# Shared down and two chunks' attention weight products as float16 halves, small work on other engines, a new item order

## The chip, the core and the metric

One core of a Trainium2 chip. The metric is device time in microseconds, the median of several runs. The engines run side by side, each with its own queue of instructions in a fixed order, and wait for one another through semaphores: TensorE (PE, matrix products), VectorE (DVE), ScalarE (ACT), GpSimd (POOL) and SyncE (SP, which only issues DMAs).

## What is computed

A block with two halves over x of 4 x 512 x 128 (four batches, here called chunks). First a state-space-like "attention" with two convolutions and a gate, then a mixture of experts with 160 experts of which 8 are used for each token:

```python
mod = (silu(c) @ wmod).reshape(4, 6, 1, 128)      # sa, ca, ga, sb, cb, gb
ga = sign(ga) * max(|ga|, 0.25)                    # gb likewise
h = layernorm(x) * (1 + ca) + sa
x = x + ga * attention(h)
h = layernorm(x) * (1 + cb) + sb
x = x + gb * ffn(h)

def ffn(x):                                        # x: (2048, 128)
    probs = sigmoid(x @ router_w.T + expert_bias)
    top_w, top_idx = top_k(probs, 8)
    top_w = top_w / (sum(top_w) + 1e-9) * 2.5
    combine = scatter of top_w to (2048, 160)
    routed = sum over e of (silu(x @ w_gate[e].T) * combine[:, e]) @ w_down[e].T
    shared = silu(x @ w_gate_shared.T) @ w_down_shared.T
    return routed + shared
```

Every expert is computed for every token; the routing weight is zero where an expert is not used. In attention a gate is multiplied with y, and y is the sum of a product of a small-rank branch (called ya here) and a product of the 256 channels of silu(convolution) with a folded 256 x 256 matrix (yb).

## The kernel before

**The loop.** The experts are taken in 40 duos of two pairs for each chunk, 160 duos in all, numbered J. In duo J TensorE makes the up products of duo J (two halves, `up`) and the down products of duo J - 4. Each value is kept as a float16 high half and a float16 low half, so a product is three float16 products of 512 columns (`split`, L1162 to L1164): twelve for a duo. ScalarE evicts the up products with silu (L813) and rounds duo J - 2 to its high half (L832). VectorE multiplies with the routing weights (gm, L1133; L1129 in duos 0 and 1) and subtracts for the low half (lo, L1122). The routing weights go to DRAM as rows (`combine`, c_out) and come back broadcast over partitions (`c_all`, issued by SyncE three duos ahead). In duos 0 and 1 they are spread by transposes instead (c0, c1, L1372).

**Around the loop.** Attention of chunk 0 and most of chunk 1 runs ahead of duo 0 with the folding of the weights (setup). The attention of chunk c + 1, the end of chunk c - 1 and the routing of the next chunk are cut into items (val, mid, tap, z, gate, ya, yb, o, bn, xh, logit, prob, max, swap, cw and so on) that stand between the duos. The order is written out by hand: `walk` lists what comes ahead of duo 0, and the table `WITH[c][d]` what follows duo d of chunk c. Each engine walks the same list and takes from it what it has to do, so the lists give the order on each engine and not the times. The 20 weight pieces of the experts are also split here into halves, on ScalarE (split_hi, L691) and VectorE (split_lo, L957), some ahead of the loop and the rest in chunk 0; a piece's split_hi waits for the split_lo two pieces before it.

**What the change touches.**
- yb0, yb1 (L1308): for each of the two halves of the output two float32 products of 512 columns, `wb` (256 x 256, folded) by `s32`; gy0 and gy1 (L1059) wait for them, then o0 and o1 (L1318).
- The shared down product (L1407) once in a chunk, in duo 4 of it, `sdw` by `ss32` in float32; `ss32` is evicted by ss (L788) from the shared up product (shup). Only 64 of the 128 partitions carry values, the others are zero.
- Routing: prob on ScalarE; then on VectorE max (eight largest), swap (marks them), cw (L1105, takes the marked), the sum (L1107 to L1112). For chunk 0 VectorE then multiplies with 1/sum (L1116); for the others ScalarE does (norm, L801). cT transposes on TensorE, cT_sb evicts on ScalarE, c_out writes to DRAM on SyncE.
- Gate factors: `gate_gain` on VectorE (L863 to L870), four small dependent operations, once for chunk 0's rows on all partitions (setup 17) and once for all four rows on four partitions (setup 6, with the addition of one, L859). SyncE then copies rows 1 to 3 to DRAM (setup 20, L524), later broadcasts them to all partitions (setup 22, L527); hm (L1001) of chunk 1 is the first to read them. Between these two SyncE issues the four DMAs of zmv(0) (L555), which wait for zl(0) on VectorE.
- Pool does the powers for the norms: rstd (L619), rms (L622), rstd2 (L625).

Of the kernel before, what the change touches and what calls it, by code (L numbers as in the profile page):

```python
# [6 lines left out]
F16 = mybir.dt.float16  # L7
ALU = mybir.AluOpType
# [3 lines left out]
P = 128  # L12
B, L, D = 4, 512, 128
DI = 2 * D
# [19 lines left out]
CRING = 4  # L34
AHEAD = 3
# [30 lines left out]
for _n, _w in (("id", P), ("ones2", P), ("isym", L), ("esym", EDGE)):  # L66
# [13 lines left out]
        5: ((13, "split_hi"),),  # L80
        6: ((1, "o0"),),
# [3 lines left out]
        13: ((15, "split_hi"), (1, "bn"),),  # L85
        15: ((2, "low"), (2, "turn"), (1, "nb2"),),
        16: ((2, "hnT"),),
        17: ((2, "val0"), (1, "t2a"),),
        18: ((1, "t2b"),),
        19: ((1, "xh"), (1, "turn2"), (14, "split_lo"), (1, "xl"),),  # L90
        22: ((15, "split_lo"),),
        24: ((16, "split_hi"),),
        26: ((2, "mid0"), (16, "split_lo"),),
        27: ((17, "split_hi"),),
        29: ((1, "prob"), (2, "tap0:0"), (1, "logit"), (17, "split_lo"), (1, "max"), (1, "swap"), (1, "shup"),),
        30: ((2, "val1"), (1, "cw"), (1, "ss"),),
        32: ((18, "split_hi"), (1, "sum"),),
        33: ((18, "split_lo"),),
        34: ((1, "norm"), (2, "mid1"),),
        35: ((2, "tap0:1"), (1, "cT"), (19, "split_hi"),),  # L100
        36: ((1, "c_out"), (19, "split_lo"), (1, "cT_sb"),),
        37: ((2, "z"),),
    },
    {
        0: ((2, "zh"),),
        1: ((2, "tap0:2"),),
        2: ((2, "tap0:3"),),
        3: ((2, "tap0:4"),),
# [1385 lines left out]
```

## Time and profile before

| | |
|---|---|
| median of 3 runs | 523.06 us (522.45 to 524.08) |
| the profiled execution | 523.21 us, of which the profile's span is 521.4 us |
| TensorE products busy | 506.5 us, 97% of the span, 2416 instructions |
| VectorE busy | 492.8 us, 95% |
| ScalarE busy | 422.8 us, 81% |
| Pool busy | 29.0 us, 6% |
| mean granted clock of TensorE | 0.993 of full speed |
| the chain that ended last | TensorE 81%, VectorE 10%, issue 3%, Pool 2%, ScalarE 1%, DMA 1% |

The profile shows one execution. Busy is the share of the span in which an engine had an instruction under way; the ends of matrix products are modelled, and a product's length in the trace includes time in which the next one already runs, so the pace of products is read from their starts or from the chain. The chain is followed back from the last instruction, at each step to what released it. The groups by line give count, busy time and mean length; the waits say who stood for whom.

### The profile page before, as it was taken

What the parts mean: (1) busy time and instruction counts of PE and PEld (TensorE: products, weight loads), DVE (VectorE), ACT (ScalarE), POOL (GpSimd) and SP (SyncE); (2) the same over time, 40 slices, a digit from 0 to 9 for tenths busy, and PEclk for the clock granted to TensorE, in tenths of its full rate; (3) what the DMA queues carried; (4) which work ended last, traced back from release to release, by engine and by line L of the source; (5) the groups of instructions that cost most, each with busy time, mean ns of one, the idle gap of its engine ahead of it and who ended that gap; (6) DMA issues with size and microseconds to landing.
All of it is one profiled execution on the core that took longest, in us unless ns stands there. A gap on an engine that the chain in (4) does not pass through costs nothing.

```text
span 521.4 us, 7182 instructions
## 1 busy us (share of the span) xinstructions
PE 506.5 (97%) x2416; PEld 245.2 (47%) x2416; DVE 492.8 (95%) x637; ACT 422.8 (81%) x690; POOL 29.0 (6%) x45
## 2 busy tenths in 40 slices
PE   7988899999999999999999999999999999999996
PEld 5644544444544444444554444444554444444442
DVE  7999999999999999999999999999889989999995
ACT  5778898888999868788899877785799877877773
POOL 6112000400000000000100000000100000000000
PEclk9899899999999999999999999999999999999999
DMA  8697346555645756564464766656355666666540
GB/s 272 250 359 302 129 144 212 162 190 196 203 163 187 235 189 207 177 214 141 138 205 143 224 213 218 205 178 195 118 189 167 230 198 211 203 207 206 209 163 20
DMA packets 33166, 101.30 MB, mean 194 GB/s; under 512 B 3685, under 2 KB 8937, under 8 KB 33129
## 3 DMA queue, kind: packets, MB, share of 16 engines
q1 hardware_dynamic: 33128, 100.84, 59.7%
q8 instruction: 19, 0.31, 0.2%
q14 instruction: 19, 0.15, 0.1%
HBM read 97.94 MB, written 2.36 MB: 192 GB/s over the span
## 4 chain that ended last, share of the span: by engine, by line
PE 81%; DVE 10%; issue 3%; POOL 2%; ACT 1%; DMA 1%; SPq 0%; DVEq 0%; ACTq 0%
PE bank L1162 25%; PE bank L1163 25%; PE bank L1164 25%; DVE s_all L1133 2%; DVE g_all L1122 1%; PE bank L1308 1%; POOL rms L622 1%; PE bank L1318 1%; DVE w L957 1%; DVE attw L1036 1%; DMA mod<-rows_mod 1%; PE bank L1372 0%; PE bank L1407 0%; SPq L555 0%; PE bank L1360 0%
## 5 line engine op out<-in xcount | busy, mean ns | idle before, releaser
L813 ACT ACTIVATE s_all<-bank 128x512 f32<-128x512 f32 x320 | 189.1, 594 | 69.9 <-PE bank L1164 68.4
L1122 DVE TENSOR_TENSOR g_all<-s_all,g_all 128x1024 f16<-128x1024 f32 x160 | 194.7, 1217 | 15.5 <-ACT g_all L832 15.2
L1133 DVE TENSOR_TENSOR s_all<-s_all,c_all 128x1024 f32<-128x1024 f32 x158 | 192.1, 1216 | 0.0
L832 ACT ACTIVATE g_all<-s_all 128x1024 f16<-128x1024 f32 x160 | 168.1, 1051 | 1.1 <-DVE s_all L1133 1.1
L1162 PE MATMUL bank<-x_h,w 128*128 128x512 f16 x320 | 121.3, 379 | 1.5 <-ACT s_all L813 1.5
L1162 PE MATMUL bank<-g_all,w 128*128 128x512 f16 x320 | 121.3, 379 | 0.7 <-DVE g_all L1122 0.7
L1163 PE MATMUL bank<-g_all,w 128*128 128x512 f16 x320 | 121.3, 379 | 0.0
L1164 PE MATMUL bank<-g_all,w 128*128 128x512 f16 x320 | 121.3, 379 | 0.0
L1164 PE MATMUL bank<-x_l,w 128*128 128x512 f16 x320 | 121.3, 379 | 0.0
L1163 PE MATMUL bank<-x_h,w 128*128 128x512 f16 x320 | 121.3, 379 | 0.0
L1162 PEld LDWEIGHTS bank<-x_h,w 128*128 128x128 f16 x320 | 31.3, 98 | 40.4 <-ACT s_all L813 5.8
L1162 PEld LDWEIGHTS bank<-g_all,w 128*128 128x128 f16 x320 | 31.3, 98 | 39.7 <-DVE g_all L1122 1.9
L1163 PEld LDWEIGHTS bank<-g_all,w 128*128 128x128 f16 x320 | 31.3, 98 | 38.2 <-issue 1.3
L1164 PEld LDWEIGHTS bank<-g_all,w 128*128 128x128 f16 x320 | 31.3, 98 | 37.7
L1164 PEld LDWEIGHTS bank<-x_l,w 128*128 128x128 f16 x320 | 31.3, 98 | 37.8
L1163 PEld LDWEIGHTS bank<-x_h,w 128*128 128x128 f16 x320 | 31.3, 98 | 35.3 <-issue 1.3
L1036 DVE SCALAR_TENSOR_TENSOR attw<-bank,vec,attw 128x511 f32<-128x511 f32 (+3 forms) x48 | 35.5, 739 | 0.1
L957 DVE SCALAR_TENSOR_TENSOR w<-w 128x1024 f16<-128x1024 f32 x20 | 24.1, 1216 | 0.0
L691 ACT ACTIVATE w<-w 128x1024 f16<-128x1024 f32 x20 | 21.0, 1053 | 0.6 <-DVE w L957 0.5
L622 POOL TENSOR_TENSOR rms<-mse,mhalf 128x4 f32<-128x4 f32 x4 | 10.6, 2661 | 186.8 <-DVE mse L979 186.8
L625 POOL TENSOR_TENSOR rstd<-ve,mhalf 128x4 f32<-128x4 f32 x4 | 7.6, 1912 | 136.9 <-DVE ve L1077 136.9
L1308 PE MATMUL bank<-attw,wb 128*128 128x512 f32 x32 | 14.9, 592 | 0.0
(229 smaller groups left out, 365.2 us busy)
## 6 DMA issues: line engine op xcount, KB each, us to landing
c_all<-combine SPq DMA_DIRECT2D x158, 512.0 KB, 3.9
w<-w_dram SPq DMA_DIRECT2D x20, 512.0 KB, 9.5
combine<-cT SPq DMA_DIRECT2D x4, 256.0 KB, 2.0
out_dram<-res SPq DMA_DIRECT2D x3, 256.0 KB, 2.4
s_all<-mats_dram SPq DMA_DIRECT2D x1, 640.0 KB, 6.6
attw<-symT_dram SPq DMA_DIRECT2D x1, 576.0 KB, 8.1
mod<-rows_mod SPq DMA_DIRECT2D x1, 576.0 KB, 4.3
res<-x_dram SPq DMA_DIRECT2D x2, 256.0 KB, 5.7
```

What stands on the lines that cost most here:

```text
L622: g.tensor_tensor(rms[:], mse[:], mhalf[:, 0:NT], ALU.pow).then_inc(s["rms_set"], 1)
L691: a(high(i), staged(i), ACT.Copy, scale=ES).then_inc(s["w_hi"], 1)
L813: a(sr[J % SRING][:, q * L:(q + 1) * L], U[q][:], ACT.Silu, scale=1.0 / ES).then_inc(s["s_done"], 1)
L832: a(gh[n % GRING], sr[n % SRING], ACT.Copy).then_inc(s["hi_set"], 1)
L957: e.scalar_tensor_tensor(out=low(i), in0=staged(i), scalar=ES, in1=high(i), op0=ALU.mult, op1=ALU.subtract).then_inc(s["w_lo"], 1)
L1036: e.scalar_tensor_tensor(out=acc[:, t0:t9], in0=val[:, t0 + d:t9 + d], scalar=v("sym_k", mid + d), in1=acc[:, t0:t9], op0=ALU.mult, op1=AL ...
L1122: e.tensor_tensor(gl[n % GRING], sr[n % SRING], gh[n % GRING], ALU.subtract).then_inc(s["lo_set"], 1)
L1133: e.tensor_tensor(sr[J % SRING], sr[J % SRING], cr[J % CRING], ALU.mult).then_inc(s["gm"], 1)
L1162: mm(dst, lh, rh, start=start, stop=False)
L1163: mm(dst, ll, rh, start=False, stop=False)
L1164: return mm(dst, lh, rl, start=False, stop=stop)
L1308: last = mm((A1, A2)[q][:], wb[:, i, q * P:(q + 1) * P], s32[:, i, :], start=False, stop=(i == ML - 1))
```

## The change

- **yb of chunks 2 and 3** (`YB16 = 2`): `wb` is split once into float16 halves (wbh on ScalarE, wbl on VectorE), `s32` of the chunk too (sxh, sxl), and each float32 product becomes three float16 ones.
- **Shared down**: `sdw` becomes `sdw_h` and `sdw_l`, with the 64 rows twice, one set in each half of the partitions; the shared up weights also stand twice, so `ss32` holds its values twice. ssh (ScalarE) rounds them to `ssx`, ssl (VectorE) puts the low half into the upper 64 partitions. Two float16 products replace the float32 one.
- **Routing scale**: norm on ScalarE multiplies the probabilities with 1/sum for all chunks, chunk 0 too; sum stands before it and cw behind it, taking the marked from the scaled ones. prob waits for swap of the chunk before, no longer for its cw.
- **Gate factors** on Pool (setup 17, and setup 23 for the four rows), each in five operations instead of four. VectorE's base0(0) and wo(0) wait for the fifth; SyncE's copy waits for the rows' sixth.
- **Order**: `walk` and `WITH` are written anew. Ahead of duo 0 there are ten weight pieces split by VectorE instead of eight, and wbl and wbh, shup(0), ss(0) and norm(0); tap1:7 and tap1:8 of chunk 1 follow it. yb0(1) and ya1(1) come behind duo 8, yb1(1) behind duo 11 (before: in the first four duos). c_out(0) stands ahead of zmv(1) on SyncE.
- Several semaphores are merged.

```diff
+YB16 = 2
...
-        0: ((1, "conv0:8:9"), (1, "base0"), (0, "shup"),),
-        1: ((8, "split_lo"), (9, "split_lo"), (1, "silu0"), (0, "cT"), (0, "ss"), (0, "c0"), (1, "ya0"),
-            (0, "cT_sb"), (0, "c1"), (1, "base1"), (9, "split_hi"), (1, "silu1"),),
-        2: ((2, "t1a"), (10, "split_lo"), (10, "split_hi"), (1, "yb0"),),
-        3: ((1, "tanh0"), (11, "split_lo"), (2, "t1b"), (1, "gate"), (11, "split_hi"), (1, "ya1"), (1, "gy0"),
-            (2, "hm"), (1, "tanh1"), (1, "yb1"),),
...
-        9: ((12, "split_lo"), (2, "square"), (2, "rms"),),
-        11: ((13, "split_lo"), (14, "split_hi"), (1, "x2"),),
-        12: ((2, "hi"), (1, "o1"),),
...
+        0: ((1, "conv0:8:9"), (1, "tap1:7"), (0, "cT"), (1, "base0"), (0, "c0"), (1, "tap1:8"), (10, "split_lo"),
+            (0, "cT_sb"), (0, "c1"), (10, "split_hi"), (1, "silu0"),),
+        1: ((1, "base1"), (0, "ssl"), (0, "ssh"),),
+        2: ((1, "ya0"),),
+        3: ((11, "split_hi"), (1, "gate"),),
...
+        8: ((2, "t1a"), (2, "hm"), (13, "split_lo"), (1, "yb0"), (1, "tanh0"), (3, "nb"), (1, "ya1"), (2, "t1b"),
+            (13, "split_hi"),),
+        10: ((2, "ha"),),
+        11: ((14, "split_lo"), (14, "split_hi"), (15, "split_hi"), (15, "split_lo"), (1, "tanh1"), (1, "yb1"),),
...
+        14: ((2, "rms"),),
+        15: ((16, "split_lo"), (2, "square"), (17, "split_hi"), (1, "x2"),),
+        16: ((2, "hi"), (1, "o0"), (1, "o1"),),
...
+        23: ((2, "sxl"), (2, "silu1"), (2, "sxh"),),
+        24: ((2, "gy0"), (2, "ya1"),),
+        25: ((2, "wo"), (2, "yb0"), (3, "hnT"), (2, "yb1"), (2, "gy1"), (3, "low"), (2, "base1"),),
...
+        20: ((3, "wo"), (3, "silu1"), (3, "sxh"), (3, "sxl"),),
+        21: ((3, "ya1"),),
+        22: ((3, "base0"), (3, "yb0"), (3, "gy0"), (3, "tanh0"), (3, "yb1"), (3, "base1"), (3, "gy1"),),
...
     att(0, "low")
-    setup(15)
+    att(0, "base0")
+    att(0, "zmv")
+    att(0, "wo")
+    att(0, "base1")
+    att(0, "tap1:0")
...
-                    sp.wait_ge(s["row_set"], 5)
-                    sp.dma_start(rowd.rearrange("o (b j) -> (o b) j", b=B - 1), row4[1:B]).then_inc(s["row_out"], 16)
+                    sp.wait_ge(s["row_set"], 6)
+                    sp.dma_start(rowd.rearrange("o (b j) -> (o b) j", b=B - 1), row4[1:B]).then_inc(s["ld_mod"], 16)
...
+            def gate_gain(rw, mag, sgn, done):
+                g.tensor_scalar(sgn, rw[:, 2, :], 0.0, 2.0, ALU.is_ge, ALU.mult).then_inc(done, 1)
+                pool.wait_ge(done, 2)
+                g.tensor_scalar(sgn, sgn, -1.0, None, ALU.add).then_inc(done, 1)
+                pool.wait_ge(done, 3)
+                g.tensor_tensor(mag, sgn, rw[:, 2, :], ALU.mult).then_inc(done, 1)
+                pool.wait_ge(done, 4)
+                g.tensor_scalar(mag, mag, 0.25, None, ALU.max).then_inc(done, 1)
+                pool.wait_ge(done, 5)
+                g.tensor_tensor(rw[:, 2, :], sgn, mag, ALU.mult).then_inc(done, 1)
...
+                if n == 17:
+                    pool.wait_ge(s["mod_set"], 1)
+                    gate_gain(mod[:, 0].rearrange("p (j d) -> p j d", d=D), gmag[:], gsgn[:], s["mod_set"])
+                elif n == 23:
+                    rows = row4[:].rearrange("b (j d) -> b j d", d=D)
+                    pool.wait_ge(s["row_half"], 1)
+                    pool.wait_ge(s["mod_set"], 6)
+                    g.tensor_scalar(rows[:, 1, :], rows[:, 1, :], 1.0, None, ALU.add).then_inc(s["row_set"], 1)
+                    gate_gain(rows, gmag[0:B], gsgn[0:B], s["row_set"])
...
+                elif n == "sxh":
+                    act.wait_ge(s["s_set"], c * ML + ML)
+                    if c > YB16:
+                        act.wait_ge(s["y_ps"], 2 * c)
+                    a(sx_h[:], s32, ACT.Copy).then_inc(s["sxh_set"], 1)
...
+                elif n == "ssh":
+                    act.wait_ge(s["ss_set"], c + 1)
+                    a(ssx[:], ss32[:], ACT.Copy).then_inc(s["ssh_set"], 1)
...
                     act.wait_ge(s["rs_set"], c + 1)
-                    act.wait_ge(s["cw_set"], c + 1)
+                    if c:
+                        act.wait_ge(s["cT_ps"], 2 * c)
                     for t in range(NT):
-                        a(cw[:, t, :], cw[:, t, :], ACT.Copy, scale=rs[:, t:t + 1]).then_inc(s["cn_set"], 1)
+                        last = a(cw[:, t, :], pr[:, t, :], ACT.Copy, scale=rs[:, t:t + 1])
+                    last.then_inc(s["cn_set"], 1)
...
+                elif n == "ssl":
+                    dve.wait_ge(s["ssh_set"], c + 1)
+                    e.tensor_tensor(ssx[INTER:], ss32[INTER:], ssx[INTER:], ALU.subtract).then_inc(s["ssl_set"], 1)
...
+                elif n == "sxl":
+                    dve.wait_ge(s["sxh_set"], c - YB16 + 1)
+                    e.tensor_tensor(sx_l[:], s32, sx_h[:], ALU.subtract).then_inc(s["sxl_set"], 1)
...
-                    if c:
-                        dve.wait_ge(s["cT_ps"], 2 * c)
+                    dve.wait_ge(s["cn_set"], c + 1)
                     dve.wait_ge(s["rp_set"], c + 1)
-                    e.scalar_tensor_tensor(out=cw[:], in0=key[:], scalar=1.5, in1=pr[:], op0=ALU.is_gt, op1=ALU.mult)\
+                    e.scalar_tensor_tensor(out=cw[:], in0=key[:], scalar=1.5, in1=cw[:], op0=ALU.is_gt, op1=ALU.mult)\
                         .then_inc(s["cw_set"], 1)
...
-                    if c == 0:
-                        dve.wait_ge(s["rs_set"], 1)
-                        dve.wait_ge(s["cw_set"], 1)
-                        e.tensor_tensor(cw[:], cw[:], bc(rs[:], E), ALU.mult).then_inc(s["cn_set"], 1)
...
+                        if c >= YB16:
+                            w = slice(q * P, (q + 1) * P)
+                            last = split((A1, A2)[q][:], (wb_h[:, i, w], wb_l[:, i, w]), (sx_h[:, i, :], sx_l[:, i, :]),
+                                         start=False, stop=(i == ML - 1))
+                            continue
...
-                        mm(Y[:], sdw[:], ss32[:], start=True, stop=False).then_inc(s["sd_ps"], 1)
+                        pe.wait_ge(s["ssl_set"], c + 1)
+                        mm(Y[:], sdw_h[:], ssx[:], start=True, stop=False)
+                        mm(Y[:], sdw_l[:], ssx[:], start=False, stop=False).then_inc(s["sd_ps"], 1)
```

## Rows read from the trace of the kernel before

**Rows 1.** Windows: stretch, then busy us (instructions) of each engine, granted clock, DMA share, GB/s

```profile
0.00:58.00 58.00, 48.19 (x245) 29.27 (x246) 52.97 (x148) 42.98 (x93) 15.77 (x40) 0.96 0.73 266
58.00:98.00 40.00, 39.72 (x184) 19.84 (x182) 38.91 (x42) 34.38 (x61) 6.46 (x1) 0.97 0.61 190
98.00:335.00 237.00, 236.36 (x1131) 111.50 (x1132) 234.55 (x276) 202.87 (x321) 4.83 (x3) 1.00 0.60 190
335.00:508.00 173.00, 173.00 (x819) 80.80 (x817) 158.47 (x165) 137.01 (x210) 1.91 (x1) 1.00 0.59 191
```

**Rows 2.** Waits of the whole span: who <- for whom: us in total, times, longest

```profile
ACT s_all L813 <- PE bank L1164: 68.4, 101, 4.1
```

**Rows 3.** Waits from 98 to 335 us, same columns: a down product's weight load

```profile
PEld bank L1162 <- DVE g_all L1122: 0.3, 1, 0.3
```

**Rows 4.** Timeline of TensorE, 93 to 102 us: start, length, line, operation, [idle before]

```profile
98.64 0.39 PE L1162 MATMUL bank<-x_h,w 128*128 128x512 f16 x1 [0.92 <-ACT s_all L813]
```

**Rows 5.** Timeline of TensorE, 50 to 60 us

```profile
56.08 0.63 PE L1357 MATMUL bank<-idf,cw 128*128 128x128 f32 x4 [1.97 <-DVE cw L1116]
```

**Rows 6.** Chain in order of time: start, us that the chain spends there, what

```profile
99.67 0.22 PE bank L1163
...
361.37 3.43 PE bank L1308 x8
...
417.84 0.86 PE bank L1407 x2
```

**Rows 7.** Groups by line and form: count | busy us, mean ns of one | idle before

```profile
L1133 DVE TENSOR_TENSOR s_all<-s_all,c_all 128x1024 f32<-128x1024 f32 x158 | 192.1, 1216 | 0.0
...
L832 ACT ACTIVATE g_all<-s_all 128x1024 f16<-128x1024 f32 x160 | 168.1, 1051 | 1.1 <-DVE s_all L1133 1.1
...
L801 ACT ACTIVATE cw<-cw,rs 128x160 f32<-128x160 f32 x12 | 4.2, 432 | 0.0
...
L1088 DVE TENSOR_TENSOR x_l<-x,x_h 128x512 f16<-128x512 f32 x4 | 2.7, 680 | 0.0
```

**Rows 8.** Timeline of VectorE, 0 to 62 us

```profile
7.05 0.27 DVE L863 TENSOR_SCALAR gsgn<-mod 128x128 f32<-128x128 f32 x1
...
8.17 1.13 DVE L989 SCALAR_TENSOR_TENSOR h<-res,mv,mod 128x128 f32<-128x128 f32 x4
...
16.89 0.69 DVE L1021 TENSOR_TENSOR hnT<-bank,hnT 128x512 f16<-128x512 f32 x1
...
29.46 0.69 DVE L1001 TENSOR_TENSOR h<-h,mod 128x512 f32<-128x512 f32 x1 [0.42 <-DMA mod<-rows_mod]
...
55.11 0.82 DVE L1116 TENSOR_TENSOR cw<-cw,rs 128x640 f32<-128x640 f32 x1
...
59.27 1.29 DVE L1129 TENSOR_TENSOR s_all<-s_all,bank 128x512 f32<-128x512 f32 x2 [0.89 <-PE bank L1372]
```

**Rows 9.** Timeline of Pool, whole span

```profile
8.28 0.60 POOL L608 TENSOR_SCALAR c_all<-vec 128x9 f32<-128x9 f32 x1
...
11.43 2.17 POOL L622 TENSOR_TENSOR rms<-mse,mhalf 128x4 f32<-128x4 f32 x1 [2.06 <-DVE mse L979]
...
90.34 6.46 POOL L622 TENSOR_TENSOR rms<-mse,mhalf 128x4 f32<-128x4 f32 x1 [39.43 <-DVE mse L979]
...
245.05 1.01 POOL L622 TENSOR_TENSOR rms<-mse,mhalf 128x4 f32<-128x4 f32 x1 [139.74 <-DVE mse L979]
```

**Rows 10.** Timeline of VectorE, 86 to 100 us

```profile
95.84 0.68 DVE L1064 TENSOR_TENSOR res<-bank,res 128x512 f32<-128x512 f32 x1
```

**Rows 11.** Timeline of SyncE's DMA issues, 0 to 62 us

```profile
19.54 0.27 SPq L524 DMA_DIRECT2D rows_mod<-row  x1
22.39 2.68 SPq L555 DMA_DIRECT2D zs<-zp  x4
...
42.73 2.50 SPq L555 DMA_DIRECT2D zs<-zp  x4
57.63 0.33 SPq L558 DMA_DIRECT2D combine<-cT  x1
```

More of the change, by code:

```diff
@@ new lines @@
+    {
+        0: ((1, "ssl"), (2, "zl"),),
+        3: ((2, "tap0:6"), (2, "base0"), (2, "gate"),),
+        4: ((2, "tap0:7"), (2, "tanh0"), (2, "zmv"), (2, "tap0:8"), (2, "tanh1"),),
+        9: ((2, "silu0"),),
+        10: ((2, "tap1:0"), (3, "hm"), (2, "tap1:1"), (3, "t1b"), (3, "t1a"), (2, "ya0"),),
+        11: ((3, "ha"),),
+        13: ((2, "tap1:2"),),
+        15: ((2, "tap1:3"),),
+        16: ((3, "square"),),
+        17: ((2, "tap1:4"),),
+        18: ((2, "tap1:5"),),
+        19: ((3, "rms"), (2, "tap1:6"),),
+        20: ((2, "tap1:7"),),
+        21: ((3, "hi"), (2, "tap1:8"),),
+        22: ((3, "turn"),),
+        23: ((2, "sxl"), (2, "silu1"), (2, "sxh"),),
+        24: ((2, "gy0"), (2, "ya1"),),
+        25: ((2, "wo"), (2, "yb0"), (3, "hnT"), (2, "yb1"), (2, "gy1"), (3, "low"), (2, "base1"),),
+        26: ((2, "x2"),),
+        27: ((2, "o0"), (2, "o1"), (2, "bn"),),
+        28: ((3, "val0"), (3, "mid0"), (3, "tap0:0"), (2, "nb2"),),
+        30: ((2, "t2a"),),
+        31: ((2, "t2b"),),
+        32: ((3, "tap0:1"), (2, "xh"), (2, "turn2"), (2, "xl"),),
+        34: ((2, "prob"), (2, "logit"), (2, "max"), (2, "swap"), (3, "tap0:2"), (2, "sum"),),
+        35: ((3, "val1"), (2, "shup"), (3, "tap0:3"),),
+        36: ((2, "c_out"), (2, "norm"), (2, "cw"), (3, "tap0:4"),),
+        38: ((2, "cT"), (2, "cT_sb"), (3, "tap0:5"), (3, "mid1"),),
+        39: ((2, "ss"), (3, "tap0:6"),),
+    },
@@ L168 @@
+        34: ((3, "sum"), (3, "shup"), (3, "ss"), (2, "rstd2"),),
+        36: ((3, "norm"), (3, "cw"), (3, "c_out"),),
+        38: ((3, "cT_sb"), (3, "cT"), (3, "ssl"), (3, "ssh"),),
+    },
+    {
+        7: ((3, "rstd2"),),
     },
@@ L241, in walk @@
     att(0, "silu1")
+    att(0, "tanh0")
+    split_lo(2)
+    setup(8)
     att(0, "conv0:8:9")
-    att(0, "tanh0")
-    att(1, "ha")
-    setup(3)
-    split_lo(0)
-    split_lo(1)
-    att(0, "gate")
-    att(0, "ya0")
+    att(1, "square")
     att(1, "rms")
     att(0, "gy0")
-    att(0, "yb0")
-    att(1, "square")
-    split_lo(2)
     att(0, "gy1")
-    att(0, "ya1")
-    att(0, "yb1")
-    att(0, "o0")
-    att(2, "nb")
-    split_hi(2)
-    split_hi(3)
-    att(0, "base1")
     split_lo(3)
-    att(0, "tanh1")
@@ L265, in walk @@
-    att(1, "hi")
+    split_lo(4)
+    att(0, "gate")
+    att(1, "wo")
     att(0, "x2")
-    att(0, "rstd2")
     att(1, "low")
     att(0, "bn")
+    att(0, "ya0")
+    split_lo(5)
+    att(0, "tanh1")
+    att(0, "ya1")
+    split_hi(3)
+    att(1, "tap1:0")
+    att(0, "yb0")
+    att(0, "rstd2")
+    split_lo(6)
+    att(0, "nb2")
+    att(0, "yb1")
+    att(0, "c_out")
+    att(0, "o0")
+    att(0, "o1")
+    att(1, "tap1:1")
+    split_lo(7)
+    split_hi(4)
     att(1, "turn")
-    split_lo(4)
@@ L293, in walk @@
-    att(0, "t2b")
-    att(0, "max")
-    att(1, "val1")
-    att(0, "c_out")
-    att(1, "z")
+    att(1, "tap1:4")
+    split_lo(8)
+    split_hi(5)
+    split_hi(6)
+    att(1, "mid1")
+    att(0, "wbh")
+    split_lo(9)
+    att(1, "zh")
+    att(0, "max")
+    att(2, "nb")
+    split_hi(7)
+    att(0, "t2a")
+    att(0, "t2b")
+    att(1, "z")
+    att(1, "zmv")
+    att(0, "sum")
+    att(0, "swap")
+    att(0, "xh")
     att(1, "conv0:0:2")
-    att(0, "swap")
     att(1, "tap1:5")
     att(1, "conv0:2:3")
+    split_hi(8)
```

385 lines of the change are left out of this document (174 added, 211 removed), and 13 rows, old and new, of the table WITH.

## The prediction, on record before the change was run

> **What bounds the kernel now.** I read the profile from the stretches inwards. First the busy time by stretch [rows 1]: from 58 us, where the expert loop starts, to 508 us TensorE is never short of work (39.7 us of 40, then 236.4 of 237, then all of 173). VectorE is almost as full up to 335 us (38.9 of 40, 234.6 of 237) and has room only after that (158.5 of 173). So two engines are tight at once, and the question for every edit is which of them it touches and where. Who waits for whom decides between them: ScalarE's evictions waited 68.4 us in total for matmuls [rows 2], while from 98 to 335 us down products waited for VectorE once, for 0.3 us [rows 3]. TensorE sets the pace; VectorE follows it closely. TensorE's one wait of some length after the start is 0.92 us at 98.64 us, for an eviction by ScalarE [rows 4]. Before 58 us it is the other way round: VectorE works 53 of 58 us and TensorE waits for it, for instance 1.97 us for the normalised routing weights at 56 us [rows 5].
>
> **The price of a product.** In the chain in order of time, one float16 product of 512 columns moves the chain on by 0.22 us; the eight pieces of four float32 products take 3.43 us, the two of the shared down product 0.86 us [rows 6]. From the first I take 2.59 us for twelve float16 products, the pace of a duo.
>
> **Part 1, attention's weight product (yb) of chunks 2 and 3.** Four float32 products become twelve float16 ones: 3.43 - 2.59 = 0.84 us less for each chunk, 1.68 us together. New on ScalarE: sxh, 128x1024 to float16, 1.05 us twice, and wbh, half of that, once; new on VectorE: sxl, 1.22 us twice, and wbl, 0.68 us once [rows 7]. yb now waits for sxl. In the new order sxl stands two duos ahead of yb in both chunks, so two duos (5.2 us) cover the two instructions (2.3 us).
>
> **Part 2, shared down.** One float32 product becomes two float16 ones (hi and lo of the activation sit in the two halves of the partitions): 0.86 - 0.43 = 0.43 us for each of four chunks, 1.72 us. New: ssh on ScalarE, by the nearest rows half of 1.05 us, so 0.5 to 0.6 us, four times; ssl on VectorE 0.68 us four times (half the partitions, the same columns), sdw_l some 0.3 us once. ss of the next chunk and the down product wait for ssl; it is placed at least three duos ahead of the product.
>
> **Part 3, routing scale.** VectorE loses the product with 1/sum in chunk 0 (0.82 us [rows 8]); ScalarE gains four scalings there (4 x 0.43 = 1.7 us [rows 7]), and in every chunk the scaling now runs beside swap instead of behind cw. cw waits for the scaling; behind it on VectorE in chunk 0 stand stat(3), a tap, wbl and duo 0. In the old order TensorE's transposes waited 1.97 us for this point. The new chain after the logits is shorter by VectorE's product and by two taps that stood inside it, but on ScalarE ss and the scaling are now inside it and more splits stand ahead of it on both engines, so I move that point by no more than 0.5 us.
>
> **Part 4, gate factors on Pool.** VectorE loses 1.12 us (four operations from 7.05 to 8.17 us [rows 8]) and, for rows 1 to 3, five more of the same form on four partitions, by my estimate as much again: 2.2 us. Pool gets eleven small operations. Its only rows are of other widths: 0.60 us for the dearest 128x9 scalar operation, 1.01 to 6.46 us for the power of 128x4 [rows 9]. I take 0.5 us for 128x128, nearest to the first, and 0.3 to 2.2 us as ends. New waits: base0(0) and wo(0) on VectorE, with everything behind them, for the fifth gate operation; SyncE's copy of the rows, behind which stand the shift of z (zmv) and the broadcast of the rows. In the old trace Pool was free at 13.6 us [rows 9] and the point where base0(0) now stands comes at about 17.5 us (low starts at 16.89 and takes 0.69 us [rows 8]): 3.9 us of cover for 2.5 us. The rows left VectorE in time for a copy at 19.54 us, but the broadcast was held until zmv's four issues ended at 25.07 us [rows 11], so a copy as late as 22 us costs nothing. zmv itself moves back by about 1 us, as base1(0) and a split now come ahead of it on VectorE; hm(1), which waited 0.42 us for the broadcast [rows 8], then waits about 1 us.
>
> The rows show when Pool is slow. rms of chunk 2 was issued while VectorE ran five operations with both inputs in SBUF and ended 0.96 us after the first one with an input in PSUM began, at 95.84 us [rows 9, 10]; the same operation at 245 us, beside an operation that reads PSUM, took 1.01 us. That is also the wait of [rows 4]: ScalarE stood at hi(2) for it. The Trainium skill, "SBUF — State Buffer", section "Who interferes with whom", says that a VectorE instruction with two SBUF inputs and a GpSimd instruction that reads SBUF share a port, and that whichever comes second stands until the first ends. The trace agrees for Pool (6.46 against 1.01 us) and shows no VectorE operation held up. By that rule VectorE too would stand where Pool came first, at most for eleven operations of my 0.5 us, 5.5 us, which would make the sum 526.0 instead of 520.5 us; this is the mechanism of the second rival.
>
> **Part 5, the order.** Against the old one: two splits more and two taps of chunk 1 fewer ahead of duo 0; yb0, ya1, yb1 of chunk 1 moved from ahead of duo 4 to behind duos 8 and 11 (4.1 us of TensorE put off: 1.72 + 0.65 + 1.72); taps of chunk 2 begun earlier. On SyncE, c_out(0) now stands ahead of zmv(1), which was long issued at 42.73 us, while c_out came at 57.63 us [rows 11]: zmv(1) then ends its four issues (2.5 us) after 60 us, and ya0(1) on TensorE, now behind duo 2, may wait up to a microsecond for it. rms(2), square(2) and hi(2) stand one duo apart instead of three, so the wait of 0.92 us may stay; I leave it in the sum. Duo 0's products on VectorE wait for the same spread weights as before, where it stood 0.89 us [rows 8].
>
> VectorE up to duo 0: minus 2.2 (gate factors), minus 0.8 (scale), minus 1.3 (two taps of 512 columns, by the 0.68 us of [rows 7]), plus 2.4 (two splits of 1024), plus 0.7 (wbl) and 0.3 (sdw_l), net minus 0.9 us; then ssl(0) and the two taps come back. I take the start at no change, with 1.5 us either way.
>
> **The sum.** TensorE loses 1.68 + 1.72 = 3.40 us, on the engine that sets the pace. Against that, VectorE up to 335 us: plus 4.2 us (sxl 1.2, ssl three times 0.68, wbl 0.7, sdw_l 0.3) minus 3.0 us, so 1.2 us more, in a stretch in which it idled 3.5 us (40 + 237 us less its busy time [rows 1]). It fits, but not at every duo: some down products will wait. I take 0.8 us for that, between nothing and the 2.1 us that TensorE gains in this stretch (three shared products, one yb). ScalarE's 6.6 us more (ssh 2.2, sxh 2.1, wbh 0.6, scaling 1.7) lie within its 68.4 us of waiting. So 523.06 - 3.40 + 0.8 = 520.5 us. The profiled execution was 523.21 us, 1.8 us over its span of 521.4 and 0.15 above the median; its counterpart would have a span of about 518.7.
>
> **The rivals.**
> *VectorE takes the gain.* If its 3.5 us of idle time up to 335 us lie where the new work can't use them, the 2.1 us are lost, and what is left is what comes after: the last shared product and chunk 3's yb, 1.27 us, so 521.8 us, within 0.3% of no change. For it: VectorE's full stretches [rows 1]. Against: in 237 us the one wait of 0.3 us, and the new order spreads the taps.
> *Pool holds the start: slower.* If each gate operation waits behind VectorE's two-input operations as the power did (2.17 us at 11.4 us [rows 9]), the five take 10.9 us against 3.9 us of cover, base0(0) and the whole loop start 7 us late: 520.5 + 7 = 527.5 us. It decides at 0.8 us each; slower than 524.6 us takes 1.6 us each. VectorE standing for Pool, at most 5.5 us, has its chance in here. For it: the blocked powers. Against: just then VectorE mostly runs stat(1) and operations that read PSUM.
> *The start gains too.* If the 1.97 us at the transposes and the 0.92 us at 98 us go, 2.9 us more: 517.6 us. For it: both have a named cause that the order touches. Against: the work in front of the transposes is not less.
>
> **How the numbers follow.** About 0.3% (1.6 us) is what a measurement of this kernel can tell. Forecast 0.52 (519 to 521.4), start gains too 0.10, VectorE takes the gain 0.24 (521.5 to 524), Pool or a late start 0.14. Faster is the first and the second, 0.62; same 0.24; slower 0.14. The range goes from 517.5 to 524.6 us: from just below the good start to where the slow rival begins.
>
> **What would show it.** Part 1: yb of chunks 2 and 3 as twelve float16 products in 2.6 us with no wait for sxl ahead of them. Part 2: 0.43 us at each shared product. Part 4: Pool's gate operations at about 0.5 us, base0(0) with no wait, hm(1) waiting about 1 us. The sum: TensorE busy throughout from 60 us, with no wait longer than the old one, and VectorE's idle time between 98 and 335 us smaller than 2.45 us. I am wrong if TensorE shows waits for VectorE of over 2 us in all in the loop, if VectorE's first product of duo 0, at 59.27 us before [rows 8], starts after 60.5 us, or if the shared products still take 0.86 us.

## The result, and the profile of the changed kernel

The changed kernel took 521.34 us (median of 11 runs, 519.88 to 522.40) beside 523.24 us before; the ratio is 0.9963, 95% interval [0.9952, 0.9975]. A second set of 12 runs gave 521.54 us beside 523.69, ratio 0.9958 [0.9946, 0.9971]. So it is faster by 1.9 to 2.2 us, 0.4%. The prediction was 520.5 us and faster: the direction and the range held. The time came out 0.8 to 1 us above the forecast; the gain, forecast at 2.6 us, was 0.4 to 0.7 us smaller, and the rest is that the kernel before also measured a little longer here than the 523.06 us that the forecast started from.

The profiled execution of the changed kernel took 520.07 us with a span of 517.9, near the lowest of its runs; their median span is 519.2. Its two traces (the second is from the experiments) differ by 1.4 us, all of it ahead of the expert loop. That is why lengths in the loop are compared below, and times of the whole kernel by medians.

The windows by stretch of the changed kernel, in the columns of [rows 1]:

```profile
0.00:58.00 58.00, 46.28 (x243) 28.26 (x243) 52.06 (x140) 44.44 (x97) 22.40 (x51) 0.97 0.72 264
58.00:98.00 40.00, 39.05 (x176) 17.71 (x177) 39.90 (x43) 37.09 (x57) 0.00 (x0) 1.00 0.61 196
98.00:335.00 237.00, 236.96 (x1155) 112.76 (x1154) 236.51 (x281) 204.17 (x332) 6.75 (x4) 1.00 0.58 190
335.00:508.00 173.00, 173.00 (x829) 80.86 (x827) 161.73 (x169) 140.15 (x214) 1.91 (x1) 1.00 0.61 190
```

VectorE's idle time from 98 to 335 us went from 2.45 us to 0.49 (237 less its busy time). From 58 to 98 us it went from 1.1 us to 0.1, but that says nothing of the change: the second trace of before (in the experiments) has 0.06 us there. TensorE is as full as it was. Two engines are at their limit together. The waits of the whole span (who <- for whom: total, times, longest), beside [rows 2]:

```profile
ACT s_all L859 <- PE bank L1200: 60.2, 94, 2.6
DVE g_all L1158 <- ACT g_all L878: 10.8, 41, 1.0
PEld bank L1198 <- DVE g_all L1158: 4.2, 12, 1.2
PE bank L1402 <- DVE cw L1142: 1.8, 1, 1.8
```

ScalarE still waits for matmuls, by 8 us less, of which the added rounding and scaling are 6.6 by the prediction's count. The weight loads of down products, which waited for VectorE once in the stretch of [rows 3], now do so oftener; the same view from 98 to 335 us:

```profile
PEld bank L1198 <- DVE g_all L1158: 2.1, 7, 0.5
```

A weight load that waits is not yet a product that waits, since loads run ahead of products (the load of the product at 66.69 us below starts at 66.48). The experiment without VectorE's subtractions below gives the price.

The two edits on TensorE do what was planned. From the timeline of TensorE (start, length, line, operation), the weight products of chunk 2:

```profile
242.57 0.38 PE L1198 MATMUL bank<-sx_h,wb_h 128*128 128x512 f16 x1
242.79 0.38 PE L1199 MATMUL bank<-sx_h,wb_l 128*128 128x512 f16 x1
...
244.95 0.38 PE L1200 MATMUL bank<-sx_l,wb_h 128*128 128x512 f16 x1
245.16 0.38 PE L1198 MATMUL bank<-x_h,w 128*128 128x512 f16 x1
```

Twelve products from 242.57 to 245.16 us, 2.59 us, with no wait in front, where the float32 form took 3.43 [rows 6]. The shared down product of chunk 0, and the product behind it:

```profile
66.69 0.38 PE L1452 MATMUL bank<-ssx,sdw_h 128*128 128x512 f16 x1
66.91 0.38 PE L1453 MATMUL bank<-ssx,sdw_l 128*128 128x512 f16 x1
67.13 0.38 PE L1198 MATMUL bank<-g_all,w 128*128 128x512 f16 x1
```

These two take 0.44 us, the float32 form 0.86 [rows 6].

Pool's gate factors, from its timeline (the last of the first five carries the result; the row set that follows ends at 20.98 us):

```profile
11.74 1.10 POOL L610 TENSOR_SCALAR gsgn<-mod 128x128 f32<-128x128 f32 x1
12.93 0.55 POOL L612 TENSOR_SCALAR gsgn<-gsgn 128x128 f32<-128x128 f32 x1
13.57 0.46 POOL L614 TENSOR_TENSOR gmag<-gsgn,mod 128x128 f32<-128x128 f32 x1
14.11 0.53 POOL L616 TENSOR_SCALAR gmag<-gmag 128x128 f32<-128x128 f32 x1
14.72 1.47 POOL L618 TENSOR_TENSOR mod<-gsgn,gmag 128x128 f32<-128x128 f32 x1
```

and two rows of VectorE's timeline at the same time, base0 of chunk 0, which reads the result, and hm of chunk 1, which reads the broadcast rows:

```profile
16.79 0.68 DVE L1040 TENSOR_TENSOR t<-h,mod 128x512 f32<-128x512 f32 x1
...
31.06 0.69 DVE L1030 TENSOR_TENSOR h<-h,mod 128x512 f32<-128x512 f32 x1 [0.98 <-DMA mod<-rows_mod]
```

base0 has no wait; hm waits 0.98 us, 0.42 in [rows 8].

**The measure used below.** The start of the first down product of duo 13 and that of duo 159 (the last) can be found in every trace. These are the rows of the changed kernel:

```profile
106.74 0.38 PE L1198 MATMUL bank<-g_all,w 128*128 128x512 f16 x1
...
512.21 0.38 PE L1198 MATMUL bank<-g_all,w 128*128 128x512 f16 x1
```

and of the kernel before:

```profile
107.91 0.38 PE L1162 MATMUL bank<-g_all,w 128*128 128x512 f16 x1
...
515.67 0.38 PE L1162 MATMUL bank<-g_all,w 128*128 128x512 f16 x1
```

So 407.76 us before and 405.47 after. This length repeats to 0.02 us between executions of the same kernel, as the second traces of both show, though their medians scatter by a microsecond and more. In the table it is called "duo 13 to 159". The sets were measured at different times and on different chips, and before's own median differs between them (523.24, 523.69, 524.02, 523.45), so kernels of different sets are compared by their ratios to before, and by microseconds only within a set.

| kernel | median us (runs) | ratio to before, 95% | duo 13 to 159, us |
|---|---|---|---|
| before | 523.24 to 524.02 (several sets) | | 407.76 and 407.77 |
| changed | 521.34 (11), 521.54 (12) | 0.9963 [0.9952, 0.9975], 0.9958 [0.9946, 0.9971] | 405.47 and 405.49 |
| yb_f32 | 522.51 (12) | 0.9985 [0.9971, 0.9998] | 407.08 |
| sd_f32 | 522.82 (12) | 0.9990 [0.9977, 1.0003] | 406.69 |
| no_halves | 524.45 (12) | 1.0014 [0.9999, 1.0028] | 408.34 |
| gate_dve | 522.31 (12) | 0.9988 [0.9973, 1.0004] | 405.48 |
| order_only | 526.53 (6) | 1.0048 [1.0031, 1.0066] | 408.21 |
| no_low | 521.25 (6) | 0.9948 [0.9932, 0.9964] | 405.24 |
| halves_old | 531.67 (4) | 1.0155 [1.0136, 1.0174] | 413.47 |
| halves_old_b | 529.09 (5) | 1.0110 [1.0093, 1.0127] | 411.27 |
| yb16_from1 | 525.99 (9) | 1.0036 [1.0017, 1.0055] | 405.40 |
| yb16_from1_b | 522.58 (12) | 0.9983 [0.9971, 0.9996] | 405.40 |

### The profile page after: what moved, and what is told of

The parts are those of the page before. It is cut to its first block, busy times and chain, and to the rows that moved or that the text cites. A ratio compares the mean times of both kernels' runs of the same rounds, so it can differ in the third digit from the quotient of the medians.

```text
span 517.9 us, 7227 instructions
## 1 busy us (share of the span) xinstructions
PE 501.1 (97%) x2424; PEld 241.9 (47%) x2424; DVE 495.1 (96%) x635; ACT 428.5 (83%) x701; POOL 31.1 (6%) x56
## 4 chain that ended last, share of the span: by engine, by line
PE 87%; DVE 4%; ACT 4%; DMA 2%; issue 1%; SPq 1%; ACTq 0%; DVEq 0%
PE bank L1198 28%; PE bank L1200 27%; PE bank L1199 27%; DMA idf<-idf_dram 1%; DVE w L986 1%; PE bank L1363 1%; DMA mod<-rows_mod 1%; PE bank L1353 1%; ACT s_all L859 1%; PE bank L1209 1%; ACT w L723 1%; SPq L566 0%; DVE attw L1065 0%; ACT g_all L878 0%; PE bank L1373 0%
## 5 line engine op out<-in xcount | busy, mean ns | idle before, releaser
L654 POOL TENSOR_TENSOR rms<-mse,mhalf 128x4 f32<-128x4 f32 x4 | 5.3, 1334 | 156.8 <-DVE mse L1008 156.8
L1363 PE MATMUL bank<-wo,attw 128*128 128x128 f32 x64 | 7.9, 276 | 2.3 <-DVE attw L1088 2.3
```

The costliest lines, as they stand in the source:

```text
L1363: last = mm(A3[:, w], gate[:, i, w], wo[:, i, :], start=(i == 0), stop=(i == ML - 1))
```

## The experiments

The theory: TensorE sets the pace, the float16 halves shorten it by 3.4 us, and little of that is lost to VectorE. The rivals: the new order is the gain and VectorE's added subtractions eat what the halves bring; or the gate factors' move to Pool is the gain, through an earlier start.

### Each kernel once more: after_again, before_again

No edit. The question was why the first two traces differ by 3.5 us in span while the medians differ by 1.9.

> The changed kernel once more, unchanged. Its first profiled execution stood 3.1 us below that of before, while the medians of all executions differ by 1.9. If the profiled execution was an early one among executions that scatter, the second profile comes out at about 521 and its span at about 519.2; if the trace shows the true difference, the second profile is again at 520.0 to 520.3 (span 517.9) and the median of this call stands 3 us below before.

Measured: the profiled execution 521.51 us, span 519.4, the median 521.54. The first branch holds: the first trace was one of the shorter among executions that scatter (519.88 to 522.40).

> The kernel before once more, for its trace. If the start scatters from run to run with where TensorE's clock falls, while the loop repeats, this trace has the same times from the down products of the fourteenth block to the end as the first (407.76 us) within 0.1 us, and another place or length of the 1.2 GHz stretches in the first 60 us; if the loop scatters too, it differs there.

Measured: 523.41 us, span 521.6, duo 13 to 159 407.77 us. The loop repeats and the start does not. What scatters shows in TensorE's timeline. The changed kernel, first trace:

```profile
35.97 2.05 PE L1363 MATMUL bank<-wo,attw 128*128 128x128 f32 x16 [2.28 <-DVE attw L1088]
...
46.08 0.38 PE L1199 MATMUL bank<-hnT,wc_l 128*128 128x512 f16 x1
46.29 0.38 PE L1200 MATMUL bank<-hnT,wc_h 128*128 128x512 f16 x1
```

and the second, the same instructions:

```profile
36.17 2.89 PE L1363 MATMUL bank<-wo,attw 128*128 128x128 f32 x16 [2.29 <-DVE attw L1088]
...
47.59 0.63 PE L1199 MATMUL bank<-hnT,wc_l 128*128 128x512 f16 x1
48.02 0.63 PE L1200 MATMUL bank<-hnT,wc_h 128*128 128x512 f16 x1
```

In the first these two products start 0.21 us apart, in the second 0.43: TensorE is at 1.2 GHz there instead of 2.4. Both times it had just waited for VectorE or ScalarE for more than a microsecond (2.29 us at 36 us, 1.45 us at 46 us). The same waits stand in the first trace, at nearly the same places, and there the clock stayed up. The windows of 36 to 52 us give the granted clock in the column before the DMA share, 1.00 in the first trace and 0.79 in the second:

```profile
36.00:52.00 16.00, 12.15 (x76) 7.05 (x77) 15.88 (x32) 14.38 (x24) 1.91 (x1) 1.00 0.88 352
```

```profile
36.00:52.00 16.00, 12.55 (x64) 7.53 (x65) 14.82 (x29) 13.15 (x21) 1.93 (x2) 0.79 0.90 357
```

In the first trace of before the granted clock was 0.79 from 8 to 16 us and 0.59 from 56 to 60 us, right where the loop begins; in the second it was 0.99 and 1.00 there, and 0.60 from 16 to 20 us. Yet their spans are 521.4 and 521.6. So a start read from one trace can be off by over a microsecond either way, and [rows 8] was such a reading.

### The halves undone, one at a time and together: yb_f32, sd_f32, no_halves

```diff
-YB16 = 2
+YB16 = 4
...
-        20: ((3, "wo"), (3, "silu1"), (3, "sxh"), (3, "sxl"),),
+        20: ((3, "wo"), (3, "silu1"),),
...
```

The splits of chunk 2 and of `wb` go too.

> The attention weight products of chunks 2 and 3 as float32 again, everything else as changed. Theory (TensorE sets the pace, the halves are the gain): TensorE gets 2 x 0.84 = 1.7 us longer, the kernel 1.5 to 1.9 slower than the changed one, near 523.0. Rival (the new order is the gain, and VectorE's added halves eat what the products bring): VectorE loses 1.9 us of work, and the time stays within 0.5 us of the changed kernel or falls.

```diff
-                        pe.wait_ge(s["ssl_set"], c + 1)
-                        mm(Y[:], sdw_h[:], ssx[:], start=True, stop=False)
-                        mm(Y[:], sdw_l[:], ssx[:], start=False, stop=False).then_inc(s["sd_ps"], 1)
+                        pe.wait_ge(s["ss_set"], c + 1)
+                        mm(Y[:], sdw[:], ss32[:], start=True, stop=False).then_inc(s["sd_ps"], 1)
...
```

ssh, ssl and sdw_l go too, and `sdw` is halved, since `ss32` still holds its values twice.

> The four shared down products as float32 again, everything else as changed. Theory (TensorE sets the pace): 4 x 0.43 = 1.7 us longer on TensorE, the kernel 1.5 to 1.9 slower than the changed one, near 523.0. Rival (the new order is the gain, VectorE eats the halves): VectorE loses 4 subtractions of 0.5 to 0.7 us, and the time stays within 0.5 us of the changed kernel or falls.

no_halves is both edits at once.

> The changed kernel with both float16 edits undone: its order, its gate factors on Pool and its routing scale on ScalarE, with float32 products throughout. Theory (the halves are the whole gain, the new order only makes room for them): 3.2 to 3.6 us above the changed kernel, so 0.5 to 1.5 us above before. Rival (part of the gain is the order's): less than 1.9 us above the changed kernel, below before.

Measured: from duo 13 to 159, where two weight products and three of the four shared products lie, yb_f32 is 1.60 us longer than the changed kernel (1.68 from the prices), sd_f32 1.21 (1.29), both together 2.86 (2.97). So on the path that sets the end TensorE's work is worth its price within 0.1 us each. Of whole kernels yb_f32 is 1.0 us above the changed one by the medians of their common set, sd_f32 1.3. no_halves is at a ratio of 1.0014 where the changed kernel stood at 0.9958 and 0.9963: the halves are worth 0.51 to 0.56%, 2.7 to 2.9 us. That is less than the 3.2 us I expected at least, but more than the whole gain of the change. The rival that the order is the gain falls: without the halves the rest of the change is 0.7 us above before (0.14%, the interval reaches just below zero; 1.0 us by the medians).

### Without VectorE's new subtractions: no_low

```diff
-    e.tensor_tensor(ssx[INTER:], ss32[INTER:], ssx[INTER:], ALU.subtract).then_inc(s["ssl_set"], 1)
+    e.tensor_tensor(ssx[INTER:, 0:8], ss32[INTER:, 0:8], ssx[INTER:, 0:8], ALU.subtract).then_inc(s["ssl_set"], 1)
...
-    e.tensor_tensor(sx_l[:], s32, sx_h[:], ALU.subtract)
+    e.tensor_tensor(sx_l[:, :, 0:4], s32[:, :, 0:4], sx_h[:, :, 0:4], ALU.subtract)
```

> The changed kernel without the work of VectorE's new subtractions: the low halves of shared down's gated values and of the scan values are formed for a few columns only, the rest of the scan values' low half is zero and the lower rows of shared down's operand keep the high half. The products on TensorE stay in number and size. Theory (TensorE sets the pace, some 0.7 us is lost to VectorE): 0 to 0.9 us below the changed kernel. Rival (VectorE has become the bound): VectorE's 2.9 us come off, 2 us or more below the changed kernel.

The subtractions that remain cover a few columns, and Pool sets `sx_l` to zero once at the start; wbl and sdw_l, ahead of the loop, stay. Measured: 521.25 us at a ratio of 0.9948, by which the whole kernel is 0.5 to 0.8 us below the changed one; the intervals overlap. From duo 13 to 159 it takes 405.24 us, 0.24 less than the changed kernel. In the view of waits from 98 to 335 us the 2.1 us of weight loads that waited for VectorE are down to

```profile
PEld bank L1199 <- DVE g_all L1159: 0.2, 1, 0.2
```

So most of those waits had cost nothing: TensorE still had products in hand. VectorE, 99.8% busy from 98 to 335 us in the changed kernel, holds TensorE up by a quarter of a microsecond behind duo 13. The rival of 2 us or more falls.

### The gate factors back on VectorE: gate_dve

```diff
+                elif n == 17:
+                    gate_gain(rows0, gmag[:], gsgn[:], s["mod_set"])
+                elif n == 20:
...
+                    gate_gain(rows, gmag[0:B], gsgn[0:B], s["row_set"])
```

> The rows' gate factors back on VectorE, at the same places of the new order, everything else as changed. Theory (the start is bounded by the order of transfers and of TensorE's items, and these factors lie beside it): 0 to 0.5 us slower than the changed kernel, first product of the loop at 58.1 to 58.6 us. Rival (the move to Pool is what brought the first product of the loop from 59.27 to 58.08 us): VectorE's 2.2 us come back into the start, the first product of the loop at 59.3 us or later, the kernel 1.2 to 2.2 us slower.

Measured: 522.31 us, 0.8 us above the changed kernel by the medians and 1.6 by the ratios (0.9988 against 0.9958; the intervals, from 0.9973 and up to 0.9971, just miss each other). The loop is the same to 0.01 us. The first product of the loop starts at 60.26 us, against 58.08 and 59.51 in the two traces of the changed kernel:

```profile
60.26 1.28 DVE L1163 TENSOR_TENSOR s_all<-s_all,bank 128x512 f32<-128x512 f32 x2
```

The truth lies between theory and rival: the move to Pool is worth 0.8 to 1.6 us, more than the 0 to 0.5 I gave it, but in a start that scatters by as much I can't say it closer. Set beside the gain of 1.9 to 2.2 us that is a large part. It doesn't explain the gain alone: no_halves has this move too and isn't faster than before.

### All of it undone but the order: order_only

no_halves and gate_dve in one kernel.

> The changed kernel with float32 in shared down and in all attention weight products and with the gate factors on VectorE: what is left of the change is the new order and the routing scale on ScalarE. Theory (the halves are the gain): equal to before within 0.7 us, 523.0 to 524.4. The two single undoings added up (1.6 us from the weight products and 1.2 from shared down behind the fourteenth block) say 2.8 to 3.8 above the changed kernel's span, which is the same. Rival (the new order is the gain): within 0.7 us of the changed kernel, 520.9 to 522.2.

Measured: 526.53 us, 0.48% above before. From duo 13 to 159 it takes 408.21 us, like no_halves; the rest is ahead of the loop. Both expectations miss: the order alone is not equal to before, it is slower, by 2.5 us (1.6 to 3.5 by the interval). Beside no_halves, which differs from it by the gate factors alone, it is 1.8 us longer (0.34%), so in this order the factors cost more on VectorE than on Pool here too. In the trace TensorE also stood longer at 1.2 GHz in the start (0.92 granted over the first 62 us, 0.94 to 0.97 in the two traces each of before and of the changed kernel); over its six executions the median of the granted clock is 0.991, 0.996 for before in the same set. The routing scale on ScalarE is still in this kernel and was never undone alone, so the 2.5 us belong to it and the order together, and I can't divide them further.

### The halves alone, in the old order: halves_old, halves_old_b

```diff
-        22: ((2, "silu1"), (1, "rstd2"), (3, "t1b"), (3, "hm"), (3, "t1a"), ...
+        22: ((2, "silu1"), (2, "sxh"), (1, "rstd2"), (3, "t1b"), (3, "hm"), (2, "sxl"), (3, "t1a"), ...
```

and the same for chunk 3, ssh and ssl behind ss, wbh and wbl ahead of the loop; the products as in the changed kernel.

> The kernel before, in its old order and with its gate factors on VectorE, with the float16 halves alone: shared down and chunks 2, 3's attention weight products (the splits put right behind the items that they need). Theory (the halves are the gain): TensorE 3.4 us shorter, about 0.8 of it lost to VectorE's added subtractions, so 2 to 3.4 us below before, 520.3 to 521.7. Rival (the new order is the gain and VectorE eats the halves): within 0.7 us of before, 523.0 to 524.4.

Measured: 531.67 us, 8 us above before. TensorE's timeline shows where most of it is:

```profile
239.42 0.38 PE L1196 MATMUL bank<-g_all,w 128*128 128x512 f16 x1
244.48 0.58 PE L1194 MATMUL bank<-sx_h,wb_h 128*128 128x512 f16 x1 [4.68 <-DVE sx_l L1120]
244.86 0.63 PE L1195 MATMUL bank<-sx_h,wb_l 128*128 128x512 f16 x1
```

I had put the subtraction one duo ahead of its products. TensorE stood 4.68 us for it and then ran eight products at half the clock (starts about 0.43 us apart instead of 0.22). In the second try the subtractions stand two duos ahead, as in the changed kernel:

```diff
+        22: ((2, "silu1"), (2, "sxh"), (2, "sxl"), (1, "rstd2"), (3, "t1b"), (3, "hm"), (3, "t1a"), ...
+        23: ((2, "base1"), (3, "square"), (3, "rms"), (2, "ya1"),),
+        24: ((2, "yb0"), (2, "gy0"), (2, "yb1"), (2, "gy1"),),
```

> The kernel before with the float16 halves alone, its old order kept but for a few items: in the first try the products of chunk 2 stood one block behind the activations that they read and waited 4.7 us for the subtraction of their low half; here each subtraction stands two blocks ahead of its products. Theory (the halves are the gain, wherever they find room): TensorE 3.4 us shorter, 0.5 to 1.5 lost, 1.9 to 2.9 us below before. Rival (it is the new order that makes the room, the halves cost the old one more than they bring): within 0.7 us of before or above it.

Measured: 529.09 us, still 5.6 us above before. The wait for the subtraction is gone and others have come; TensorE's waits from 98 us on:

```profile
PE bank L1193 <- ACT s_all L832: 4.2, 4, 2.3
PE bank L1358 <- DVE attw L1081: 1.4, 2, 1.2
```

The longest, 2.29 us at 243 us, is an up product that waits for an eviction; on ScalarE that eviction stands behind silu1 of chunk 2 (which itself waited 1.68 us for VectorE), the new rounding (1.06 us) and the normalisation of chunk 3 (1.63 us). Less the 2.97 us that the halves save, these waits are most of the 3.5 us by which duo 13 to 159 is longer than before. The other 2.1 us lie ahead of it (duo 13's product starts at 110.28 us, 107.91 and 108.13 in the traces of before). There the shared down product of chunk 0 waits for its own subtraction:

```profile
PE bank L1447 <- DVE ssx L1113: 1.1, 1, 1.1
```

So the rival of the second try holds as far as my two placements go: put into the old order by hand, the halves cost more than they bring. It is not shown that no placing in the old order would do.

### Chunk 1's products as halves too: yb16_from1, yb16_from1_b

```diff
-YB16 = 2
+YB16 = 1
...
-        7: ((1, "silu1"),),
+        7: ((1, "silu1"), (1, "sxh"), (1, "sxl"),),
```

> The changed kernel with chunk 1's attention weight products as float16 halves too. Theory (TensorE sets the pace): 0.84 us less on TensorE, VectorE 0.6 more in a stretch where it idles 0.5 us in 237: 0.3 to 0.8 us below the changed kernel. Rival (VectorE has no room left): the block that gets the subtraction has its down products wait for it, no gain or up to 0.6 us slower.

Measured: 525.99 us, by the ratios about 4 us above the changed kernel. The same fault as above, in TensorE's timeline:

```profile
79.41 0.38 PE L1200 MATMUL bank<-g_all,w 128*128 128x512 f16 x1
82.91 0.59 PE L1198 MATMUL bank<-sx_h,wb_h 128*128 128x512 f16 x1 [3.12 <-DVE sx_l L1126]
83.29 0.63 PE L1199 MATMUL bank<-sx_h,wb_l 128*128 128x512 f16 x1
```

A wait of 3.1 us and the low clock behind it. The second try:

```diff
-        8: ((2, "t1a"), (2, "hm"), (13, "split_lo"), (1, "yb0"), (1, "tanh0"), ...
-        10: ((2, "ha"),),
+        8: ((1, "sxl"), (2, "t1a"), (2, "hm"), (13, "split_lo"), (1, "tanh0"), ...
+        10: ((2, "ha"), (1, "yb0"),),
```

> Chunk 1's attention weight products as float16 halves too, with the subtraction one block later and the products two blocks later than in the first try, where they waited 3.1 us for it. Theory (the wait was one of place): the wait is gone, TensorE has 0.84 us less, the kernel is 0.3 to 0.8 us below the changed one. Rival (VectorE has no room in this stretch): the subtraction's 1.1 us show up as waits of the down products, 0 to 0.6 us above the changed kernel.

Measured: 522.58 us, by the ratios 1 to 1.3 us above the changed kernel. The products no longer wait for the subtraction, but an up product waits for ScalarE:

```profile
85.85 0.39 PE L1198 MATMUL bank<-x_h,w 128*128 128x512 f16 x1 [1.82 <-ACT s_all L859]
```

On ScalarE that eviction came at 85.20 us, behind 3.0 us of normalisation, gate and splitting in one piece and, a little earlier, the new rounding (1.06 us). 0.84 us less work against 1.8 us of waiting: the third pair of halves found no free place where I tried it. The rival was right that there is no room, but the engine without room is ScalarE at this point. No run beats the changed kernel with the same computation.

## Why the prediction was right, step by step

**What bounds the kernel.** TensorE, with VectorE close behind. Shown: 2.97 us of products put back cost 2.86 us (no_halves), while VectorE's new subtractions in the loop taken away bring 0.24 us (no_low), both from duo 13 on.

**Parts 1 and 2.** The prices were right: 2.59 us for yb without a wait ahead of it, two products of 0.22 us for shared down, and 1.60 and 1.21 us measured against 1.68 and 1.29. VectorE's idle time fell from 2.45 to 0.49 us, as the check asked.

**The 0.8 us for down products that wait for VectorE.** It was picked between two bounds, from no row, and is too large for the loop: 0.24 us from duo 13 on. For the whole kernel no_low's ratio would allow 0.5 to 0.8 us, too wide to decide. Of the 3.5 us of idle time that the prediction counted on, the second trace of before has 2.5. [rows 3], which the prediction read as a waiting product, is a waiting weight load; after the change these waits grew to 2.1 us and cost almost nothing.

**From the loop to the sum.** From duo 13 to 159 the change should bring 2.97 us. Four transposes of chunk 2 (turn, 0.44 us: 104.23 to 104.67 us in the trace of before) stood ahead of that point in the old order and behind it in the new one; with the 0.24 that leaves 2.29, and 2.29 us is measured.

**Parts 3 to 5, the start.** Taken at no change, with 1.5 us either way. no_halves is the whole change without the halves, and it stands 0.7 us above before (1.0 by the medians). So the start, the order and the small moves together cost 0.7 to 1 us; some 0.3 of that is outside the span (below). This is the term that was mis-sized, inside its bounds. Put together: 3.4 us from TensorE, less 0.3 for VectorE, less 0.7 to 1, is 2.1 to 2.4 us, against 1.9 and 2.2 measured.

That the term came out small is in part luck, for it hides two large ones of opposite sign: the order with the routing scale costs 2.5 us (order_only, 1.6 to 3.5), and the gate factors' move to Pool gives 1.8 us of it back (no_halves beside order_only; 0.8 to 1.6 in gate_dve). The prediction had counted both into a start that doesn't change. Where the order pays shows in TensorE's timeline of the changed kernel,

```profile
44.90 0.41 PE L1373 MATMUL bank<-idf,h 128*128 128x128 f32 x2 [1.45 <-ACT h L793]
...
58.59 0.63 PE L1417 MATMUL bank<-idf,x 128*128 128x128 f32 x4 [0.99 <-ACT x L838]
```

beside the same transposes in the kernel before, which come without such a wait (in its second trace the lower ones wait 0.35 us):

```profile
44.10 0.41 PE L1328 MATMUL bank<-idf,h 128*128 128x128 f32 x2
...
60.18 0.60 PE L1372 MATMUL bank<-idf,x 128*128 128x128 f32 x4
```

There the old order had other products in front, which the new one puts off: six of a convolution (1.3 us) and ya0 of chunk 1. Work that is put off leaves a hole where TensorE waits anyway. No run fills these holes, so that they are the cost is argued from the traces and not shown.

**Part 4's waits.** The price of a gate operation, 0.5 us, fits nine of the eleven (0.45 to 0.77 us). The first and the fifth of the first set took 1.10 and 1.47 us. At 11.74 us VectorE was in the middle of this, which reads both inputs from SBUF, and at 14.72 us of another such:

```profile
10.96 1.36 DVE L930 TENSOR_TENSOR attw<-attw,s_all 128x1152 f32<-128x1152 f32 x1
...
14.53 1.35 DVE L936 TENSOR_TENSOR wc_l<-attw,wc_h 128x1152 f16<-128x1152 f32 x1
```

Pool's operations ended 0.5 and 0.3 us after these two ended (12.84 after 12.32 us, 16.19 after 15.88). By the rule of the Trainium skill, "SBUF — State Buffer", section "Who interferes with whom", Pool's read stands until VectorE's two-input instruction ends; the trace agrees for both. The blocking is real but hits two operations of eleven in this trace; in the second trace four took 0.90 to 1.53 us. With the gaps between them the five operations took 4.45 us (4.24 in the second trace) and not 2.5: 0.8 to 0.9 us each, the price at which the prediction let its rival decide, and more than its 3.9 us of cover. base0 still found its input ready, by 0.6 and 0.3 us, since Pool came free at 11.7 and 12.5 us and not at 13.6. This step held by luck. The rival in which Pool holds the start falls all the same: the first product of the loop came at 58.08 and 59.51 us, not after 60.5.

**The wait of 0.92 us at 98 us** [rows 4] was left in the sum and is gone: the power of chunk 2, issued at 103.59 us, took 1.91 us instead of 6.46 [rows 9]. The total doesn't show it: by the medians the span shrank by 2.2 and 2.5 us in the two sets, of which 2.29 us lie from duo 13 on, so nearly all that was saved ahead of that point was lost there again.

**ya0(1) behind zmv(1).** Expected up to a microsecond. In both traces of the changed kernel these products come without a wait; in the trace of yb_f32, where SyncE's four issues took 3.77 instead of 2.50 us, there is one of

```profile
64.69 0.38 PE L1196 MATMUL bank<-zs,waf_h 128*128 128x512 f16 x1 [1.01 <-DMA zs<-zp]
```

So the wait is possible, and whether it comes depends on the execution.

**The rivals.** VectorE takes the gain: no, by no_low from duo 13 on. The start gains too: no, though the first trace alone, with a first product at 58.08 us instead of 59.27, would have said so; the second trace of the same kernel says 59.51.

## What to carry to other kernels

Where two engines are full together, an edit that takes work from one and gives it to the other pays only if each new instruction has a place in the order some two blocks ahead of its reader, on all engines it passes; the same edit with the same prices was worth 2.7 us less or 5.6 us more time, by the order alone. In both cases here a place that was a block too late cost the wait and, behind it, a stretch of products at half the clock. A term that is put at nothing can hold two that nearly cancel, so undo its parts one at a time. Compare lengths between two fixed instructions in the loop, which repeat to 0.02 us, before trusting differences of whole spans of single executions, whose starts differ by over a microsecond.

## What the runs showed of the hardware that was not expected

**Time outside the span.** The time of an execution less its span is 1.80 us in all kernels with the gate factors on VectorE (median over 35 runs of before 1.80, gate_dve 1.81, order_only 1.79, halves_old 1.81, halves_old_b 1.79) and 2.11 to 2.16 us in all with the factors on Pool (changed kernel 2.15 and 2.13, yb_f32 2.16, sd_f32 2.11, no_halves 2.12). In no_low, which has one more instruction on Pool, it is 2.27 us. So the move costs a third of a microsecond that no view of the trace shows, and the prediction had carried over 1.8. Whether it lies ahead of the first recorded instruction or behind the last was not tried.

**The clock in the start.** The same program, with the same waits of TensorE at nearly the same places, ran at 1.2 GHz in different stretches of its first 60 us in different executions (36 to 52 us in one trace of the changed kernel, 8 to 16 us in the other; 8 to 16 and 56 to 60 us in one of before, 16 to 20 us in the other). What decides this was not found. From duo 3 to TensorE's last products, the traces show such a stretch only behind the waits of 3.1 and 4.7 us that the misplaced subtractions caused.
